# Instruction order in a fused attention and mixture-of-experts layer: queries, a norm, expert 0's lower parts and the combine transpose

## What was changed

Four moves of instructions and one swap of banks; no arithmetic is added or taken away.

- `queries(0)` on TensorE goes ahead of the last `key_input_sum`, and the small weight products ahead of the second; `exp_queries(0)` goes ahead of the copy of `knT` on ScalarE, `query_features(0)` ahead of `ksum_heads` on VectorE.
- The norm of token tile 3 goes from ScalarE to VectorE, so that ScalarE loads its gelu tables right after `scales2(1)`.
- `lo0(0)` goes into the routing, behind `gaps`; `lo0(1)` goes ahead of the scaling copy of the combine transpose.
- The combine transpose on TensorE goes from ahead of expert 3 to between expert 3's two chunks. Outputs 0 to 5 swap banks 4 and 7, and with them what outputs 0 and 1 wait for.

```diff
--- before.py
+++ after.py
@@ -159,7 +159,7 @@
         LAST = E - 1
         OUTPUTS = [(e, slice(0, HW)) for e in range(E - 1)]
         OUTPUTS += [(E - 1, slice(h * HW // 2, (h + 1) * HW // 2)) for h in range(2)]
-        y_ps = [bank[b] for b in (4, 7, 4, 7, 4, 7, 6, 3, 1)]
+        y_ps = [bank[b] for b in (7, 4, 7, 4, 7, 4, 6, 3, 1)]
 
         NAMES = """x_own_in x_other_in wk_in w_attn_in small_in w1_in w2_in
             unit_set one_set filled consts_set center_set ident_set masks_once masks_set
@@ -372,9 +372,9 @@
                 act.wait_ge(s["q_ps_done"], h + 1)
                 A.activation(exp_q[:, cols(2 * h, 2)], q_ps[h], ACT.Exp, bias=minus_one[:, :]).then_inc(s["exp_q_done"], 1)
 
+            exp_queries(0)
             act.wait_ge(s["knT_ps_done"], TILES)
             A.activation(knT[:, :], knT_ps, ACT.Copy).then_inc(s["knT_done"], 1)
-            exp_queries(0)
             exp_queries(1)
 
             def copy(dst, src):
@@ -411,8 +411,6 @@
             act.wait_ge(s["xn2T_done"], 1)
             A.activation(xn2_hi[:, cols(0, 2)], xn2T_ps[0], ACT.Copy).then_inc(s["xn2_hi_done"], 1)
             scales2(1)
-            act.wait_ge(s["rstd2_done"], 2)
-            norm2(3)
             A.preload_act_table_set(GELU_TABLES)
 
             def gelu(i, c):
@@ -500,10 +498,10 @@
                 t = cols(2 * h, 2)
                 V.scalar_tensor_tensor(qfT[:, t], exp_q[:, t], 1.0, q_ps[h], ALU.min, ALU.max).then_inc(s["qf_done"], 1)
 
+            query_features(0)
             dve.wait_ge(s["ksum_done"], 1)
             dve.wait_ge(s["masks_set"], 1)
             V.tensor_tensor(ksum_heads[:, :], ksum_ps, head_mask[:, :], ALU.mult).then_inc(s["ksum_heads_done"], 1)
-            query_features(0)
             query_features(1)
             dve.wait_ge(s["kvT_ps_done"], 1)
             V.tensor_tensor(kvT_heads[:, :], kvT_ps, head_mask[:, :], ALU.mult).then_inc(s["kvT_done"], 1)
@@ -549,12 +547,18 @@
             normed_lo(0)
             dve.wait_ge(s["rstd2_done"], 2)
             norm2(2)
+            norm2(3)
             router_logits(2)
-            dve.wait_ge(s["xn2_act"], 2)
             router_logits(3).then_inc(s["logits_done"], 1)
             dve.wait_ge(s["xn2T_done"], 2)
             V.tensor_copy(xn2_hi[:, cols(2, 2)], xn2T_ps[1]).then_inc(s["xn2_hi_done"], 1)
             normed_lo(1)
+
+            def lo0(h):
+                dve.wait_ge(s["gelu_done"], h + 1)
+                t = cols(2 * h, 2)
+                V.tensor_tensor(hidden_lo[:, 0, :, t], bank[1 + h][:, :].rearrange("p (c n) -> p c n", c=FC),
+                                hidden_hi[:, 0, :, t].bitcast(F32), ALU.subtract).then_inc(s["lo_dve"], 1)
 
             routed = [0]
 
@@ -584,6 +588,7 @@
             ranked = step(V.tensor_tensor(order[:, :, :], at_least, rank[:, :, :], ALU.mult))
             after(both_gaps)
             V.tensor_tensor(gaps[:, :, :], gap1, gap2[:, :, :], ALU.add).then_inc(s["gaps_done"], 1)
+            lo0(0)
             after(aboves)
             after(ranked)
             in_order = step(V.scalar_tensor_tensor(ordered[:, :, :], above, 2.0 * E, order[:, :, :], ALU.mult, ALU.add))
@@ -604,12 +609,6 @@
                 h = h_ps[LAST % 3][c][:, :]
                 V.tensor_tensor(h, h, combine_all[:, LAST, :], ALU.mult).then_inc(s["hidden_weighed"], 1)
 
-            def lo0(h):
-                dve.wait_ge(s["gelu_done"], h + 1)
-                t = cols(2 * h, 2)
-                V.tensor_tensor(hidden_lo[:, 0, :, t], bank[1 + h][:, :].rearrange("p (c n) -> p c n", c=FC),
-                                hidden_hi[:, 0, :, t].bitcast(F32), ALU.subtract).then_inc(s["lo_dve"], 1)
-
             def lo(i, c):
                 if i == LAST:
                     dve.wait_ge(s["hi_done"], i * FC + c + 1)
@@ -639,12 +638,11 @@
                 V.tensor_tensor(acc[:, t], y_ps[n][:, t], acc[:, t], ALU.add)\
                     .then_inc(s[("halves_first", "halves_second")[h]], 1)
 
+            lo0(1)
             dve.wait_ge(s["combT_ps_done"], 1)
             V.tensor_scalar(combineT[:, :], combT_ps, 0.5, None, ALU.mult).then_inc(s["combT_done"], 1)
-            lo0(0)
             dve.wait_ge(s["x1T_done"], 2)
             V.tensor_tensor(acc[:, :], x1T_ps[:, :], x_boT[:, :], ALU.add).then_inc(s["added"], 1)
-            lo0(1)
             lo(1, 0)
             lo(1, 1)
             lo(2, 0)
@@ -737,19 +735,19 @@
             keys(2)
             keys(3)
             key_input_sum(0)
-            key_input_sum(1)
             pe.wait_ge(s["w_attn_in"], 16)
             T.matmul(wqvc_ps, center, w_attn_sb[:, 0:2 * D], start=True, stop=True).then_inc(s["wqvc_ps_done"], 1)
             pe.wait_ge(s["small_in"], 16)
             T.matmul(cr_ps, center, smalls_sb[:, ROUTER:ROUTER + E], start=True, stop=True).then_inc(s["cr_ps_done"], 1)
-            key_input_sum(2)
-            key_input_sum(3)
 
             def queries(h):
                 T.matmul(q_ps[h], wqc, xsT[:, cols(2 * h, 2)], start=False, stop=True).then_inc(s["q_ps_done"], 1)
 
+            key_input_sum(1)
+            key_input_sum(2)
             pe.wait_ge(s["wqvc_done"], 1)
             queries(0)
+            key_input_sum(3)
 
             def residual(j):
                 T.matmul(x1_ps[j], x_boT[:, cols(j)], center_router[:, :], start=True, stop=False)
@@ -793,8 +791,8 @@
             attention(1)
 
             def normed_columns(h):
-                pe.wait_ge(s["xn2_dve"], h + 1)
-                pe.wait_ge(s["xn2_act"], h + 1)
+                pe.wait_ge(s["xn2_dve"], 1 + 2 * h)
+                pe.wait_ge(s["xn2_act"], 1)
                 for j in pairs[h]:
                     last = T.transpose(xn2T_ps[h][:, cols(j % 2)], xn2[:, j, :], ident[:, :])
                 last.then_inc(s["xn2T_done"], 1)
@@ -822,14 +820,17 @@
                     last = from_rest(i, c, t)
                     if t.stop == HW:
                         last.then_inc(s["h_done"], 1)
+                    if (i, c) == (3, 0):
+                        pe.wait_ge(s["combine_done"], 1)
+                        T.transpose(combT_ps, combine[:, :, :].rearrange("p e j -> p (e j)"), ident[:, :]).then_inc(s["combT_ps_done"], 1)
 
             def output_products(n):
                 i, t = OUTPUTS[n]
                 dst = y_ps[n][:, t]
                 if n == 0:
+                    pe.wait_ge(s["combT_done"], 1)
+                if n == 1:
                     pe.wait_ge(s["added"], 1)
-                if n == 1:
-                    pe.wait_ge(s["combT_done"], 1)
                 if 2 <= n < 6:
                     pe.wait_ge(s["weighed"], n - 1)
                 if i % EXPERTS_PER_PART == 0:
@@ -869,8 +870,6 @@
             last.then_inc(s["h_done"], 1)
             hidden_products(1, half[1])
             hidden_products(2, half[1])
-            pe.wait_ge(s["combine_done"], 1)
-            T.transpose(combT_ps, combine[:, :, :].rearrange("p e j -> p (e j)"), ident[:, :]).then_inc(s["combT_ps_done"], 1)
             for i in range(3, E):
                 if i % EXPERTS_PER_PART == 0:
                     pe.wait_ge(s["w1_lo_done"], i // EXPERTS_PER_PART + 1)
```

## What the kernel has to compute

```python
# linear attention, 16 heads, on h = layernorm(x)
q, k, v = h @ wq.T, h @ wk.T, h @ wv.T
qf, kf = elu(q) + 1, elu(k) + 1
k_sum = sum(kf, over the sequence)
out = (qf @ (kf.T @ v)) / (sum(qf * k_sum) + 1e-6)
x = x + out @ wo.T + bo
# experts, E = 8, F = 256, K = 2, on h = layernorm(x)
top, idx = top_k(h @ router_w.T, 2)
combine = zeros(T, E); combine[token, idx] += softmax(top)
hmid = gelu(h @ w1[e].T + b1[e])
y = hmid @ w2[e].T + b2[e]
x = x + sum over e of combine[:, e] * y
```

## Baseline

| what | value |
|---|---|
| time, median of 3 runs | 50.48 us (50.24 to 50.93) |
| the profiled execution: time, span of its slowest core | 50.95 us, 49.2 us |
| spans of the cores | 48.1 to 49.2 us |
| busy: PE, ACT, POOL, DVE | 42.0, 32.2, 34.6, 32.0 us |
| mean granted TensorE clock, all cores | 0.987 to 1.000 |
| share of the chain that ended last: ACT, PE, DVE | 40%, 34%, 9% |

### One profiled run, no edit

One profiled execution on the slowest core, in us unless ns is written; L12 is line 12 of the kernel. 1 busy time (PEld: TensorE's weight loads), 2 busy tenths in 40 slices (PEclk: granted clock), 3 DMA queues, 4 the chain that ended last, 5 costly groups with the idle time before them and its releaser, 6 DMA issues.

```text
span 49.1 us, 796 instructions; the slowest of 8 cores (48.1 to 49.2 us)
## 1 busy us (share of the span) xinstructions
PE 42.0 (86%) x235; PEld 34.8 (71%) x235; DVE 32.0 (65%) x109; ACT 32.2 (65%) x71; POOL 34.6 (70%) x47
## 2 busy tenths in 40 slices
PE   1999989999999978999928999999999999968000
PEld 1899749999788943999814887887788778847000
DVE  2305984970056668769689750923799999996910
ACT  3600777563637885999999999999999944500000
POOL 1820069999999999999999509199999487487000
PEclk9999999999999999999999999999999999999999
DMA  0099898999500000000000025238996000000033
GB/s 0 22 278 284 131 192 227 293 360 380 247 7 13 0 0 0 0 0 7 0 0 13 8 87 158 102 122 295 292 375 243 25 13 0 0 0 0 7 112 102
DMA packets 2501, 5.40 MB, mean 110 GB/s; under 512 B 288, under 2 KB 960, under 8 KB 2240
## 3 DMA queue, kind: packets, MB, share of 16 engines
q1 hardware_dynamic: 2496, 5.34, 34.6%
HBM read 5.06 MB, written 0.28 MB: 109 GB/s over the span
## 4 chain that ended last, share of the span: by engine, by line
ACT 40%; PE 34%; DVE 9%; issue 4%; POOLq 3%; POOL 3%; DVEq 1%
ACT hidden_hi L421 15%; ACT bank L423 9%; PE bank L680 5%; ACT hidden L423 5%; PE bank L715 4%; PE bank L722 4%; ACT hidden_hi L430 3%; PE bank L694 3%; ACT bank L431 3%; POOLq L51 3%; POOL acc L319 3%; DVE bank L605 3%; PE bank L683 3%; ACT bank L445 2%; PE bank L758 2%
## 5 line engine op out<-in xcount | busy, mean ns | idle before, releaser
L289 POOL TENSOR_TENSOR w_lo<-w_sb,w_hi 128x512 fp32r<-128x512 f32 x8 | 10.2, 1278 | 0.6
L421 ACT ACTIVATE hidden_hi<-bank,smalls_sb 128x512 fp32r<-128x512 f32 x12 | 9.5, 794 | 0.0
L319 POOL TENSOR_TENSOR acc<-acc,weighted_y 128x512 f32<-128x512 f32 x6 | 7.8, 1294 | 1.9 <-DVE weighted_y L625 1.0
L809 PE MATMUL bank<-xn_hi,w_hi 128*128 128x256 f32 (+1 forms) x22 | 7.8, 355 | 1.3 <-DVE hidden_lo L610 1.2
L618 DVE TENSOR_TENSOR hidden_lo<-bank,hidden_hi 128x512 fp32r<-128x512 f32 x10 | 6.7, 678 | 2.9 <-ACT bank L423 2.9
L810 PE MATMUL bank<-xn_hi,w_lo 128*128 128x256 f32 (+1 forms) x22 | 7.3, 333 | 0.0
L813 PE MATMUL bank<-xn_lo,w_hi 128*128 128x256 f32 (+1 forms) x22 | 7.1, 332 | 0.0
L313 POOL TENSOR_TENSOR hidden_lo<-hidden,hidden_hi 128x512 fp32r<-128x512 f32 x4 | 5.2, 1288 | 2.8 <-ACT hidden L423 2.8
L839 PE MATMUL bank<-hidden_hi,w_hi 128*128 128x512 f32 (+1 forms) x18 | 6.6, 372 | 0.0
L840 PE MATMUL bank<-hidden_hi,w_lo 128*128 128x512 f32 (+1 forms) x18 | 6.6, 370 | 0.0
L809 PEld LDWEIGHTS bank<-xn_hi,w_hi 128*128 128x128 f32 x22 | 4.1, 188 | 2.9 <-DVE hidden_lo L610 1.9
(11 more groups left out here) (126 smaller groups left out, 91.5 us busy)
## 6 DMA issues: line engine op xcount, KB each, us to landing
combine_all<-combine_dram SPq DMA_DIRECT2D x8, 256.0 KB, 8.4
w_sb<-w1T SPq DMA_DIRECT2D x1, 1024.0 KB, 8.7
w_sb<-w2T SPq DMA_DIRECT2D x1, 1024.0 KB, 10.7
x_sb<-x_tok SPq DMA_DIRECT2D x2, 256.0 KB, 3.5
out<-acc SPq DMA_DIRECT2D x2, 128.0 KB, 1.8
w_attn_sb<-w_attn SPq DMA_DIRECT2D x1, 192.0 KB, 4.9
smalls_sb<-smalls SPq DMA_DIRECT2D x1, 80.0 KB, 5.2
wk_sb<-wkT SPq DMA_DIRECT2D x1, 64.5 KB, 3.8
```

The costliest lines, as they stand in the source:

```text
L289: g.tensor_tensor(lo[:, part(n)], whole[:, part(n)], hi[:, part(n)].bitcast(F32), ALU.subtract)\
L319: g.tensor_tensor(acc[:, :], acc[:, :], weighted_y[:, e, :], ALU.add).then_inc(s["added"], 1)
L421: A.activation(hidden_hi[:, i, c, :], h, ACT.Gelu, bias=bias).then_inc(s["hi_done"], 1)
L809: T.matmul(dst, w1_hi[:, chunk(i, c)], xn2_hi[:, t], start=True, stop=False)
```

## Measured

The edit cost 3.4% of the run time.

| | before | after |
|---|---|---|
| time, median of 4 runs | 50.7 us (50.24 to 51.29) | 52.28 us (51.86 to 52.61) |
| ratio of the runs that are compared | | 1.034, 95% interval 1.020 to 1.048 |
| the profiled execution: time, slowest core's span | 50.95, 49.2 us | 52.48, 50.8 us |
| spans of the cores | 48.1 to 49.2 us | 48.5 to 50.8 us |

The change makes the kernel 3.4% slower, some 1.6 us by the medians; the interval leaves 2 to 5%. The ratios in this text are formed only of executions within 1.5% of the fastest of their kernel and without one die (four of the cores) well behind the other (here all four after, and all before but the one of 51.29 us). All cores run the same program, yet their spans lie 2.3 us apart after the change, against 1.1 us before.

The account below looks back on a forecast made before the run. The prediction took ScalarE to bound the kernel in the experts' stage, so changes counted by the start of the tanh: +0.36 - 0.05 = +0.3 us, taking 50.48 to 50.8 us, between 50.0 and 51.3.

Parts of the forecast that it names:

- ScalarE bounds the experts' stage: Experts' stage: ScalarE runs without a gap from the tanh at 24.24 to 38.57; VectorE's and GpSimd's last work follows.
- The moved queries cost 0.36 us: Ahead of the denominators: the copy of knT is no longer hidden behind the queries, moving all behind by +0.36 us.
- The earlier tables give 0.05 us only: ScalarE ahead of the tanh: tables load some 0.4 us sooner, but the tanh waits for the gaps; 0.05 us kept.
- TensorE's 1 us at expert 3 is slack: Expert 3's first chunk: TensorE wins about 1 us, but ScalarE's gelus have their inputs in time already.
- The combine copy comes 1.1 us later: Combine copy and its DMAs: about 1.1 us later; the first weighing has about that much room.
- The strongest way to the other side: Queries' order costs nothing, and the tables' 0.4 us and TensorE's 1 us both reach the tail: 49.7 us.
- the term set to zero: Lower parts: the combine copy and DMAs about 1.1 us later, covered by the first weighing's room; nothing in the sum.

## Review

### Why the prediction was wrong

Forecast were 50.8 us, measured 52.28, 1.6 us above the kernel before. In what follows the tanh is the routing's one tanh on ScalarE; a weighing is VectorE's step that adds an expert's bias to its output and multiplies it by the combine weights, numbered in VectorE's order; and a core is late when its fifth weighing is clearly more than 17.5 us behind its tanh (17.53 us at most on those in time).

The main cause of the 1.6 us is that the combine weights reach VectorE too late on some cores. The change puts expert 0's two lower parts ahead of the copy that the store of these weights waits for, so the copy stands 2.3 us behind the tanh in place of 1.56. In the profile two of eight cores then wait 2.2 and 2.6 us for the loads of the first two experts, against 1.1 us on the worst core before. With the same loads but no weighing waiting for them, the changed kernel took 1.001 (0.996 to 1.007) of the time before, in place of 1.034, while the kernel before gained only 1.2% by the same edit (0.988, 0.978 to 0.997). With only that part of the change put back (expert 0's lower parts, the combine transpose and the banks) the kernel took 1.012 (0.995 to 1.029), and no core of its profile was late.

Point by point:

- *ScalarE bounds the experts' stage.* Right on cores whose loads are in time: 17.46 to 17.5 us from the tanh to the fifth weighing, in both kernels. Wrong on the cores with late loads: there the chain of core 2 after the change runs through DMA and VectorE, with 4% on ScalarE.
- *The moved queries cost 0.36 us, since the copy of knT loses its cover.* Right in kind, the size a little short: TensorE stood still for 0.37 us ahead of the key totals (the product of ones and knT), and these started 3.40 us behind the first key sum in place of 2.97. The 0.43 us stays as it is up to the tanh (13.22 to 13.65 us behind the first key sum) on every core; 0.3 had been forecast.
- *The earlier tables give 0.05 us only, since the tanh waits for the gaps (the differences of the router's scores that it takes in).* Right that the gain is lost there: the load starts 0.82 us behind the copy of the first normed columns, in place of 1.22, and ScalarE then waited 0.36 us for the gaps. Not even the 0.05 us was kept: the tanh starts 0.21 to 0.22 us behind the start of the gaps in both kernels.
- *TensorE's 1 us at expert 3 is slack.* Right: it started that expert some 1.25 us sooner, counted from the tanh, and no core got shorter by more than 0.05 us, neither from the tanh to the fifth weighing nor from the tanh to VectorE's last operation.
- *The combine copy comes 1.1 us later, and the first weighing has about that much room.* This is the step that failed. The delay was right (0.74 + 0.43 us = 1.17 us), and only the 0.74 us counts against the room, since the 0.43 us moves the weighings too. The room was right for the first weighing of core 0: before the change its load landed 7.06 us behind the tanh and was wanted at 8.08. But the eight loads land one behind the other, and the second one had less. It is wanted 10.39 us behind the tanh, and before the change it landed at 7.30 to 11.56 us on the eight cores, on cores 5, 2 and 6 too late already (10.48, 10.63 and 11.56). After the change it landed at 8.20 to 12.45 us; on core 2 it took 8.04 us, and that weighing waited 2.00 us. The loads took no longer than before (the second one 3.6 to 7.9 us before, 3.8 to 8.0 us after), they only started later. The time is that of the slowest of eight cores, so the room that counts is the smallest. The page before already had it: it put 1.1 us of idle time ahead of the weighings down to a combine load.
- *The strongest way to the other side* was looked for in gains that reach the tail; none did. The danger lay on the near side, in the term set to zero.

Not every wait costs time. Between the second weighing and the third there is about 1.0 us to spare (2.31 us apart in time, 1.27 us apart on a late core). With the second weighing 11.34 us behind the tanh (core 7 after the change, whose weighings waited 1.18 us in all) the third was in time; with 11.58 us (core 6 before) it was 0.15 us late, and the fourth 1.06 us. So here some 1 us of lateness is free, and 0.15 us more cost 1.06 us. (With the store alone held back, one core as late at its second weighing, 11.62 us, lost nothing; its GpSimd operation started 0.14 us later too.)

That step is a second effect, which made the price of a wait larger. Behind the third weighing VectorE adds the last expert's output bias. This last bias reads two tensors in SBUF, and GpSimd's subtraction for a lower part, which reads two as well, starts at about the same time. On a core in time VectorE comes first: its operation takes 0.77 us and GpSimd's 1.76. On core 6 before the change, late by only 0.15 us at the third weighing, GpSimd wins and the last bias takes 1.85 us. This agrees with the Trainium skill, page SBUF — State Buffer, section "Who interferes with whom", by which a VectorE instruction with two SBUF inputs contends with a GpSimd instruction that reads SBUF. With the last bias left out and all waits kept, a core as late at its third weighing as a late one of the changed kernel (13.42 and 13.43 us behind the tanh) was at 17.53 us in place of 19.06 at the fifth, and the kernel took 1.010 (1.006 to 1.015). How much of that 1.5 us is the lengthening (1.05 us by the durations) and how much the room that one operation less gives was not parted by a run.

Sum: 0.43 us (0.9%) is the order ahead of the tanh, and the waits for late loads with what they set off are the rest, about 2.5% (2.1% by the two kernels whose weighings wait for no load). The intervals of the comparisons are 0.8 to 6% wide, and those that bear on the sum come from different chips; the split rests on the stretches inside the cores, which on cores in time repeat within 0.07 us.

### What to carry to other kernels

Room ahead of a DMA's landing is read on every core and for every consumer of the queue, not for the first one on one core: the metric takes the slowest. Work put into a short chain that ends in a store and a reload is paid at the reload, even where each engine looks idle enough. A late wait can cost nothing up to a point and then more than its own length once it changes which of two engines comes first. Moving an instruction that covers a copy's latency uncovers the copy.

### What the runs showed of the hardware

- Eight loads of 256 KB each, issued within 3.2 to 4.2 us on every core at about the same time, landed 3.1 to 9.3 us after their issue, and cores with the same program differed: 5.8 us in the median on one core and 8.4 on another of the same execution.
- The same eight loads taken from rows of an input array had medians of 10.2 to 10.7 us on cores 2, 3, 6 and 7, and of 5.1 to 6.0 us on the other four. Why these four was not tried.
- A 128x512 fp32 operation of VectorE with two tensors in SBUF took 0.75 to 0.84 us where it started 0.12 to 0.24 us ahead of GpSimd's 128x512 lower part, which then took 1.74 to 1.79 us in place of 1.29. VectorE's took 1.80 to 1.85 us where GpSimd's operation started from 0.04 us ahead of it to 0.02 us behind it, and 1.09 us once, where it started 0.50 us ahead of the lower part but 0.75 us behind an addition that GpSimd was still running. In all of the lengthened ones it ended 0.55 us behind the end of the GpSimd operation that it met: 1.29 + 0.55 us is 1.84. The Trainium skill, page SBUF — State Buffer, section "SBUF: two separate sides", calls the shared pair of ports an exclusive lock. These durations agree: one operation waits for the other's end, and the two do not run at half speed. By that page the one that starts first keeps the pair; on two cores VectorE's record starts 0.01 and 0.02 us ahead of GpSimd's lower part and VectorE was still the one held up, so at such distances the order of the records does not tell who wins.
